# Scoring the means of the squares for two tiles together in the third layer of a four-layer graph network

## The chip, the cores and the metric

The kernel runs on all eight cores of one Trainium2 chip. Every core computes 16 of the 128 graphs by the same program on its own data, and the cores exchange nothing. The metric is the device time in microseconds of the slowest core. Each core has engines that run side by side, each in the order of its own instruction list: TensorE (PE in the profile; PEld is its weight loading), VectorE (DVE), ScalarE (ACT), GpSimd (POOL) and SyncE (SP, which here only starts transfers). They meet through semaphores that the program sets and waits for by hand. Sums of matrix products land in PSUM, everything else lies in SBUF.

## What is computed

Four graph layers run one after the other over 128 graphs of 64 nodes with 128 features each; each layer adds its result to its input and normalises every node's row. The change lies in the third layer:

```python
def _L2_gnn_ref(x, adj, W1, b1, W2, b2, gamma, beta):
    def _layernorm(y, gamma, beta):
        mu = jnp.mean(y, axis=-1, keepdims=True)
        var = jnp.mean(jnp.square(y - mu), axis=-1, keepdims=True)
        return (y - mu) * jax.lax.rsqrt(var + LN_EPS) * gamma + beta
    hi = jnp.einsum('bsh,hk->bsk', x, W1[:H])
    hj = jnp.einsum('bsh,hk->bsk', x, W1[H:])
    h = jax.nn.relu(hi[:, :, None, :] + hj[:, None, :, :] + b1)
    y = jnp.einsum('bijk,kl->bijl', h, W2) + b2
    y = _layernorm(y, gamma, beta)
    return jnp.einsum('bij,bijh->bih', adj, y)

x = _layernorm(x + _L0_gnn_ref(...))   # layer 0: messages of pairs of nodes, twice
x = _layernorm(x + _L1_gnn_ref(...))   # layer 1: attention over the neighbours
x = _layernorm(x + _L2_gnn_ref(...))   # layer 2: above
x = _layernorm(x + _L3_gnn_ref(...))   # layer 3: normalised adjacency
```

So every pair of nodes (i, j) of a graph has a vector y of 128 features. For its layernorm the kernel needs the mean of the squares of the centred y over the features, one number per pair.

## The kernel before

The third layer runs in two parts. The first, which the change touches, goes over 32 tiles (NG * TILES = 2 x 16) of 2048 pairs each, features on the partitions. It gives only the standard deviation of every pair; the second part ("near" in the code, steps NEAR_L0 on) weighs the messages with it.

For each tile four steps hand over to each other:

- VectorE forms the sums of the two nodes' parts (`l2_form`, L1057) in one of four slots of `pairs`. The relu over it is done by VectorE itself for even tiles from 2 on (`l2_clip_dve`, L1063) and by ScalarE for the others (`l2_relu`, L1075).
- TensorE multiplies with the centred second weight (`l2_product(tile, h)`, L1092). A tile is two halves, h = 0 and 1, of two 512-column products each; half h goes to `wide[h]` in PSUM. It waits until the square of the same half of the tile before is done.
- ScalarE squares a half from PSUM to SBUF with the bias added (`l2_square(tile, h)`, L1099).
- TensorE takes the mean over the features (`l2_mean(tile)`, L1111) for all four 512-column pieces of the tile at once: each is a product with a one-column window, written to 32 of the 128 output partitions, in the bank `scores[0]` (half of `side`) for tiles 0 to 15 and `scores[1]` (`sums_b`) for the others.

In the profile each of these 32-bit matrix products is two records: eight records for a tile's products, eight for its means.

The squares have two homes, the halves of `pool_tile`, used in turn (`tile % 2`). A square waits until the means of the tile that had its home are done.

TensorE's list has in one round of its loop: the first half of tile T, the means of tile T-1, the second half of T. ScalarE's has: the square of T's first half, its relu of tile T+2 where that is odd, the square of the second half. Single steps of the second layer's end and of the next stage are put into both lists by the tile's number, behind the second half on TensorE and between the two squares on ScalarE: for instance at tile 3 an exponential, at 6 a turning of weights (L983) and its copy (L993), at 8 the sums of the second layer (L1015, L1017) and, on ScalarE, the square root of its statistics (L773, which VectorE's L1024 and L768 prepare), at 11 to 13 three linear steps (L803, L808), at 17 the standard deviations of the first 16 tiles (L1119), at 22 a second turning and copy. At tiles 1 and 2 TensorE still scores two last tiles of the second layer (L905).

The message layers (the first layer, and the second part of the third) keep their per-node terms in `c_pos` and `c_neg`; the first part of the third layer doesn't use these. The second part writes them again from tile 25 on.

Of the kernel before, what the change touches and what calls it, by code (L numbers as in the profile page):

```python
# [19 lines left out]
ACT = mybir.ActivationFunctionType  # L20
# [5 lines left out]
P = 128  # L26
NB, N, D = 128, 64, 128
# [4 lines left out]
CH = 512  # L32
TILES = 4 * GU
# [16 lines left out]
C_BSELF, C_BNB, C_A1B, C_B1, C_A2, C_A2B, C_B2C, C_EPS = range(8)  # L50
# [24 lines left out]
FORM_ORDER = ([("l1", 0, n) for n in range(DVE_TILES[0])] + [("l1", 1, n) for n in range(EARLY)]  # L75
              + [("l2", 0), ("l2", 1), ("l1", 1, EARLY), ("l2", 2), ("l1", 1, EARLY + 1)]
              + [("l2", tile) for tile in range(3, NG * TILES)])


def form_slot(*form):  # L80
# [53 lines left out]
def maxed_through(s, k=3):  # L134

    return sum(tile[:2] <= (s, k) for tile in NEAR_DVE)
# [40 lines left out]
def after(eng, semaphore, count):  # L177

    if count > 0:
        eng.wait_ge(semaphore, count)  # L180


def program(nc, out, x_nodes, x_feats, adj_cross, adj_diag, adj_nodes_d, adj_rows_d,
# [3 lines left out]
    def sb(name, shape, dt=F32):  # L187
        return ctx.enter_context(nc.sbuf_tensor(name, shape, dt))
# [4 lines left out]
    def sems(prefix, names):  # L193
        return {nm: sem(f"{prefix}_{nm}") for nm in names.split()}

    with ctx:
# [21 lines left out]
        cols = sb("cols", [P, 8])  # L218
# [17 lines left out]
        windows = sb("windows", [P, 4, 4, 160])  # L236
        spread = sb("spread", [P, 2, 4 * CH], BF16)
        parts = sb("parts", [P, 2, PARTS, D], BF16)
        c_pos = sb("c_pos", [P, 4, 2, D])
        c_neg = sb("c_neg", [P, 4, 2, D])  # L240
        a_sb = sb("a_sb", [P, 2, D])
        a_full = sb("a_full", [P, D])
        a_rest = sb("a_rest", [P, D])
# [9 lines left out]
        forms = pairs  # L253
        pool_tile = sb("pool_tile", [P, 2, TILE])
        near_wide_a = pool_tile[:, :, :].rearrange("p z (y c) -> p (z y) c", y=2)
        squares = pool_tile[:, :, :].rearrange("p z (h c) -> p z h c", h=2)
        hs = sb("hs", [P, NG, CH])
        hn = sb("hn", [P, CH])
        p1 = sb("p1", [P, NG, CH])
# [19 lines left out]
        wide = [ctx.enter_context(nc.psum_tensor(f"wide{h}", [P, 2 * CH], F32)) for h in range(2)]  # L279
# [26 lines left out]
        def flat_count(s):  # L306
# [5 lines left out]
        l2 = sems("l2", "staged lin_filled lin_out formed clipped relued y_filled squared scored std_out inverted weighed "  # L312
                        "turned blocks_out summed sum_out")
# [69 lines left out]
        def near_taken(eng, n):  # L383

            tile = SPREADS[n]
            if tile in NEAR_POOL:
                eng.wait_ge(near["copied"], NEAR_POOL.index(tile) + 1)
            else:
                eng.wait_ge(near["maxed"], NEAR_DVE.index(tile) + 1)
# [705 lines left out]

        def l2_square(act, tile, h):
            act.wait_ge(l2["y_filled"], 2 * tile + h + 1)
            after(act, l2["scored"], tile - 1)
            nc.scalar.activation(squares[:, tile % 2, h, :], wide[h][:, :], ACT.Square, bias=cols[:, C_B2C:C_B2C + 1]) \  # L1099
                .then_inc(l2["squared"], 1)  # L1100

        def l2_mean(pe, tile):

            g, t = divmod(tile, TILES)
            pe.wait_ge(l2["squared"], 2 * tile + 2)
            if t == 0:
                pe.wait_ge(l1["cut"], g + 1)
                if g == 1:
                    pe.wait_ge(l1["x_new"], 2)
            for q in range(4):  # L1110
                m = nc.tensor.matmul(scores[g][32 * q:32 * q + 32, :], window_mean[:, 31 - t:63 - t],  # L1111
                                     squares[:, tile % 2, q // 2, (q % 2) * CH:(q % 2 + 1) * CH],
                                     start=(t == 0), stop=(t == TILES - 1))
            m.then_inc(l2["scored"], 1)

# [497 lines left out]
        @block.tensor  # L1613
        def _(pe):
            pe.wait_ge(loaded["w0"], 16)
            for s in range(2):
                near_project(pe, s)
            pe.wait_ge(sel_ready, 1)
            for s in range(NEAR_L0):
                for k in range(4):  # L1620
                    near_pe(pe, s, k)
                    step = 4 * (s - NU - GU - 2) + k - 2
                    if step == 0:
                        near_taken(pe, last_in_bank(2, NEAR_L0))
                    if 0 <= step < 5:
                        l1_lin_pe(pe, 0, step)
            near_weigh(pe, NEAR_L0 - 1, 2)
            near_output(pe, NEAR_L0 - 2)
            near_weigh(pe, NEAR_L0 - 1, 3)
            lin_at = (7, 8, 8, 9, 9)  # L1630
            for pos in range(TILES):
                l1_score(pe, 0, pos)
                if pos == 1:
                    near_gather(pe, NEAR_L0 - 1)
                if pos == 2:
                    near_output(pe, NEAR_L0 - 1)
                if pos == 4:
                    pe.wait_ge(near["x_new"], NEAR_L0)
                    l1_score_c(pe, 0)
                    pe.wait_ge(prep, 7)  # L1640
                    pe.wait_ge(built, 7)
                    nc.tensor.matmul(proj[:, 0:1], rows[0:1, R_B2C, :], ones[0:1, :], start=True, stop=True) \
                        .then_inc(b2c_filled, 1)
                if pos == lin_at[0]:
                    pe.wait_ge(b2c_out, 1)
                for j in range(5):
                    if pos == lin_at[j]:
                        l1_lin_pe(pe, 1, j)
                if pos == 5:
                    pe.wait_ge(l1["c_out"], 1)  # L1650
                    l1_neighbours_pe(pe, 0)
            pe.wait_ge(near["r_out"], NEAR_L0)
            pe.wait_ge(l1["q_out"], 2)
            l1_score_c(pe, 1)
            for pos in range(LATE_POS[0]):
                l1_score(pe, 1, pos)
                if pos == 2:
                    pe.wait_ge(l1["c_out"], 2)
                    turn_weights(pe, l1, 0, misc)
                if pos == 3:  # L1660
                    l1_combine(pe, 0, wide[0][:, 0:CH])
                if pos == 8:
                    l2_lin_pe(pe, 0, 0)
                if pos == 9:
                    l2_lin_pe(pe, 0, 1)
                    l2_lin_pe(pe, 0, 2)
                if pos == 12:
                    l1_neighbours_pe(pe, 1)
            for tile in range(NG * TILES):
                l2_product(pe, tile, 0)  # L1670
                if tile > 0:
                    l2_mean(pe, tile - 1)
                if tile >= NG * TILES - 3:
                    near_spread(pe, NEAR_L0, 8 * NEAR_L0 + 2 * (tile - NG * TILES + 3))
                l2_product(pe, tile, 1)
                if 1 <= tile < 1 + len(LATE_POS):
                    l1_score(pe, 1, LATE_POS[tile - 1])
                if tile == 6:
                    turn_weights(pe, l1, 1, misc)
                if tile == 8:  # L1680
                    pe.wait_ge(l1["cut"], 2)
                    l1_combine(pe, 1, sums_b)
                if 11 <= tile < 14:
                    l2_lin_pe(pe, 1, tile - 11)
                if tile >= NG * TILES - 3:
                    near_spread(pe, NEAR_L0, 8 * NEAR_L0 + 2 * (tile - NG * TILES + 3) + 1)
                if tile == TILES + 6:
                    turn_weights(pe, l2, 0, misc)
                if tile == TILES + 7:
                    l2_sum_pe(pe, 0, misc)  # L1690
                if tile == TILES + 8:
                    pe.wait_ge(l2["sum_out"], 1)
                    near_project(pe, NEAR_L0)
                if tile == TILES + 10:
                    near_project(pe, NEAR_L0 + 1)
            for s in range(NEAR_L0, NEAR):
                for k in range(4):
                    near_pe(pe, s, k)
                    if (s, k) == (NEAR_L0 + 1, 3):
                        pe.wait_ge(near["maxed"], maxed_through(NEAR_L0, 2))  # L1700
                        turn_weights(pe, l2, 1, proj)
                    if (s, k) == (NEAR_L0 + 2, 1):
                        l2_sum_pe(pe, 1, proj)
                    if (s, k) == (NEAR - 2, 3):
                        l3_gather(pe, 0)
                    if (s, k) == (NEAR - 1, 1):
                        l3_output(pe, 0)
            near_weigh(pe, NEAR - 1, 2)
            near_weigh(pe, NEAR - 1, 3)
            near_output(pe, NEAR - 2)  # L1710
            near_gather(pe, NEAR - 1)
            near_output(pe, NEAR - 1)
            l3_gather(pe, 1)
            l3_output(pe, 1)
            l3_gather(pe, 2)
            l3_output(pe, 2)
# [65 lines left out]
```

## Time and profile before

| | us |
|---|---|
| median of 3 runs | 478.3 (477.75 to 479.01) |
| the profiled execution | 478.75 |
| its span on the slowest core | 475.9 |
| spans of the eight cores | 472.6 to 475.9 |

The profile is of the slowest core. It gives each engine's busy time, the groups of instructions by line, and the timeline of one engine; a timeline row that merges several records says how many. Times in it run from the start of the span.

### The profile page before, as it was taken

How to read it: one execution, taken by the hardware profiler on the slowest of the kernel's cores; microseconds unless marked ns; L12 is line 12 of the kernel's file. 1: busy time of each engine (PE TensorE's matmuls, PEld its weight loads, DVE VectorE, ACT ScalarE, POOL GpSimd, SP SyncE). 2: the span in 40 equal slices, each digit the busy share in tenths (PEclk: the TensorE clock that was granted, in tenths of full speed). 3: DMA queues.
4: the chain of work that ended last, by engine and by line, in shares of the span. 5: the costliest groups of instructions: out<-in, count | busy, mean ns of one | idle time of the engine just before them, and what ended most of it. 6: DMA issues, size and time to landing. Idle time of an engine off the chain costs nothing.

```text
span 475.9 us, 7181 instructions; the slowest of 8 cores (472.6 to 475.9 us)
## 1 busy us (share of the span) xinstructions
PE 429.3 (90%) x2578; PEld 156.7 (33%) x2578; DVE 386.8 (81%) x394; ACT 263.9 (55%) x473; POOL 229.1 (48%) x317
## 2 busy tenths in 40 slices
PE   3789999999979799788999899999999998998882
PEld 2233333333322242223233333333333233332331
DVE  5899999999998988879799461887544489998886
ACT  3157665555643367677586486677666633453323
POOL 2678888888962778890041000001033015798451
PEclk9999999999999799799999999999999999999995
DMA  3740000000000000000000000000000000000001
GB/s 101 210 121 12 15 11 12 15 10 17 11 9 1 1 1 1 1 0 1 0 1 0 0 1 1 1 1 0 0 3 12 3 10 10 9 12 14 1 1 44
DMA packets 12489, 8.05 MB, mean 17 GB/s; under 512 B 10272, under 2 KB 11296, under 8 KB 12456
## 3 DMA queue, kind: packets, MB, share of 16 engines
q1 hardware_dynamic: 11672, 6.20, 5.0%
q0 software_dynamic: 352, 1.08, 0.7%
q8 instruction: 20, 0.33, 0.3%
q10 hardware_dynamic: 432, 0.33, 0.3%
q14 instruction: 13, 0.11, 0.1%
HBM read 4.72 MB, written 0.52 MB: 11 GB/s over the span
## 4 chain that ended last, share of the span: by engine, by line
PE 62%; POOL 11%; DVE 10%; ACT 7%; issue 5%; DMA 3%; SPq 1%; POOLq 0%; ACTq 0%; DVEq 0%
PE wide L1092 21%; PE sums_b L457 12%; DVE pairs L608 5%; PE wide L410 5%; PE sums_b L1111 3%; PE side L1111 3%; POOL pool_tile L888 3%; PE side L410 2%; POOL pool_tile L432 2%; DMA spread<-parts 2%; PE sums_b L905 2%; PE side L905 2%; ACT pool_tile L1099 2%; PE misc L376 1%; DVE pairs L876 1%
## 5 line engine op out<-in xcount | busy, mean ns | idle before, releaser
L608 DVE TENSOR_TENSOR pairs<-wide,c_neg 128x1024 f32<-128x1024 f32 x130 | 153.9, 1215 | 7.6 <-PE wide L410 6.3
L1092 PE MATMUL wide<-pairs,w 128*128 128x512 f32 x256 | 121.3, 608 | 1.3 <-ACT pairs L1075 1.3
L457 PE MATMUL sums_b<-pairs,windows 128*32 128x512 f32 x768 | 102.3, 605 | 0.9 <-DVE pairs L608 0.7
L1057 DVE TENSOR_TENSOR pairs<-p,q 128x2048 f32<-128x2048 f32 (+1 forms) x33 | 73.5, 2245 | 34.6 <-PE wide L1092 24.6
L1099 ACT ACTIVATE pool_tile<-wide,cols 128x1024 f32<-128x1024 f32 x64 | 71.0, 1114 | 39.6 <-PE wide L1092 39.0
L608 DVE TENSOR_TENSOR pairs<-side,c_neg 128x1024 f32<-128x1024 f32 x46 | 56.1, 1219 | 17.5 <-PE side L410 17.3
L1092 PEld LDWEIGHTS wide<-pairs,w 128*128 128x128 f32 x256 | 45.0, 189 | 69.4 <-issue 64.1
L410 PE MATMUL wide<-spread,sel 64*128 64x512 bf16 x280 | 52.1, 391 | 8.0 <-DVE pairs L608 7.2
L559 ACT ACTIVATE r_sb<-sums_b,block_of 128x128 f32<-128x128 f32 x92 | 26.2, 368 | 40.6 <-PE sums_b L457 40.6
L432 POOL TENSOR_TENSOR pool_tile<-pool_tile,c_pos 128x1024 f32<-128x1024 f32 x16 | 37.9, 2368 | 15.3 <-ACT pool_tile L422 15.3
L876 DVE TENSOR_TENSOR pairs<-p,wide 128x2048 f32<-128x2048 f32 x19 | 42.3, 2278 | 1.0 <-ACT wide L846 1.0
L888 POOL TENSOR_TENSOR pool_tile<-p,q 128x2048 f32<-128x2048 f32 x11 | 39.7, 3622 | 6.0 <-PE side L905 5.1
L1134 POOL TENSOR_TENSOR weights<-inv_rows,adj_rows 128x512 f32<-128x512 f32 x2 | 2.6, 1288 | 79.8 <-DVE inv_rows L1128 79.8
L641 POOL TENSOR_TENSOR a_full<-a_sb,rows 128x128 f32<-128x128 f32 x23 | 14.4, 625 | 54.3 <-ACT a_sb L533 54.2
L1075 ACT ACTIVATE pairs<-pairs 128x2048 f32<-128x2048 f32 x16 | 30.4, 1902 | 1.2 <-DVE pairs L1057 1.2
L566 ACT COPY rt_sb<-misc 128x128 f32<-128x128 f32 x24 | 6.3, 264 | 43.7 <-PE misc L474 43.7
L410 PEld LDWEIGHTS wide<-spread,sel 64*128 64x128 bf16 x280 | 12.4, 94 | 54.1 <-DVE pairs L608 37.0
L653 POOL TENSOR_TENSOR r_half<-r_sb 128x256 f32<-128x256 f32 x23 | 16.8, 729 | 23.2 <-issue 21.9
L457 PEld LDWEIGHTS sums_b<-pairs,windows 128*32 128x32 f32 x768 | 15.6, 108 | 32.9 <-issue 24.5
L410 PE MATMUL side<-spread,sel 64*128 64x512 bf16 x104 | 20.5, 392 | 5.7 <-DMA spread<-parts 3.8
L893 ACT ACTIVATE pool_tile<-pool_tile 128x2048 f32<-128x2048 f32 x11 | 21.0, 1908 | 3.5 <-POOL pool_tile L888 3.5
L1063 DVE TENSOR_SCALAR pairs<-pairs 128x2048 f32<-128x2048 f32 x15 | 20.4, 1363 | 0.5
(199 smaller groups left out, 577.5 us busy)
## 6 DMA issues: line engine op xcount, KB each, us to landing
spread<-parts SPq DMA_DIRECT2D x142, 16.0 KB
w<-in_mats SPq DMA_DIRECT2D x1, 768.0 KB, 11.3
rows<-in_row_pack SPq DMA_DIRECT2D x1, 640.0 KB, 7.8
adj_rows<-in_adj_rows_d POOLq DMA_DIRECT2D x1, 512.0 KB, 5.2
adj_loops<-in_adj_diag POOLq DMA_DIRECT2D x1, 512.0 KB, 5.8
x<-in_x_nodes SPq DMA_DIRECT2D x1, 512.0 KB, 9.0
x_t<-in_x_feats SPq DMA_DIRECT2D x1, 384.0 KB, 7.1
adj_blocks<-in_adj_cross SPq DMA_DIRECT2D x1, 320.0 KB, 6.7
```

Source lines behind the costliest of these rows:

```text
L410: m = nc.tensor.matmul(near_bank(n)[:, h * CH:(h + 1) * CH], sel[of_half, b, :], spread[of_half, s % 2, k * CH:(k + 1) * CH], start=True, ...
L432: nc.gpsimd.tensor_tensor(at, at, c_pos[:, s % 4].unsqueeze(2).to_broadcast([P, 2, 4, D]), ALU.add) \
L457: m = nc.tensor.matmul(near_sums[32 * q:32 * q + 32, :], windows[:, s % 4, q, 32 * k:32 * k + 32], pairs[:, pairs_slot(s, k), at * CH:(at ...
L559: m = nc.scalar.activation(r_sb[:, e, :], near_sums[:, e * D:(e + 1) * D], ACT.Copy, scale=block_of[:, e:e + 1])
L608: nc.vector.tensor_tensor(pairs[:, pairs_slot(s, k), b * 2 * CH:(b + 1) * 2 * CH].rearrange("p (h i d) -> p h i d", h=2, d=D), near_bank(n ...
L876: nc.vector.tensor_tensor(tile_out(forms[:, form_slot("l1", g, n), :]), a, c, ALU.max).then_inc(l1["formed"], 1)
L888: nc.gpsimd.tensor_tensor(tile_out(pool_tile[:, m % 2, :]), a, c, ALU.subtract).then_inc(l1["pooled"], 1)
L1057: nc.vector.tensor_tensor(out_of[:, rows_of], a[:, rows_of], c[:, rows_of], ALU.add) \
L1075: nc.scalar.activation(slot, slot, ACT.Relu).then_inc(l2["relued"], 1)
L1092: m = nc.tensor.matmul(wide[h][:, c * CH:(c + 1) * CH], w[:, W2C, :], forms[:, form_slot("l2", tile), (2 * h + c) * CH:(2 * h + c + 1) * C ...
L1099: nc.scalar.activation(squares[:, tile % 2, h, :], wide[h][:, :], ACT.Square, bias=cols[:, C_B2C:C_B2C + 1]) \
L1111: m = nc.tensor.matmul(scores[g][32 * q:32 * q + 32, :], window_mean[:, 31 - t:63 - t], squares[:, tile % 2, q // 2, (q % 2) * CH:(q % 2 + ...
```

## The change

The means of two tiles are taken behind each other, behind the first half of every even tile: `means_behind(T)` gives (T-2, T-1) for even T from 2 to 24 and nothing for odd T below 24; from 25 on it gives (T-1,), as before. These are 12 pairs, tiles 0 to 23. So that a square needn't wait for means that come later, squares of tiles below 24 (`PAIRED`) have three homes in turn: the two halves of `pool_tile` and, as the third, the 2048 columns of `c_pos` and `c_neg`, which are now the two halves of one tensor `c_both`. Their place and size stay. From tile 24 on two homes are used in turn. A square waits for the means of the tile that had its home last (`square_before`).

```diff
+PAIRED = TILES + 8
+
+def square_slot(tile):
+    return tile % 3 if tile < PAIRED else tile % 2
+
+def square_before(tile):
+    return max([-1] + [t for t in range(tile) if square_slot(t) == square_slot(tile)])
+
+def means_behind(tile):
+    if tile > PAIRED:
+        return (tile - 1,)
+    return (tile - 2, tile - 1) if tile >= 2 and tile % 2 == 0 else ()
...
-        c_pos = sb("c_pos", [P, 4, 2, D])
-        c_neg = sb("c_neg", [P, 4, 2, D])
+        c_both = sb("c_both", [P, 2, 4, 2, D])
+        c_pos, c_neg = c_both[:, 0], c_both[:, 1]
...
-        squares = pool_tile[:, :, :].rearrange("p z (h c) -> p z h c", h=2)
+        squares = [pool_tile[:, z, :] for z in range(2)] + [c_both[:, :].rearrange("p z s b d -> p (z s b d)")]
+
+        def squares_of(tile, at, width):
+            return squares[square_slot(tile)][:, at:at + width]
...
         def l2_square(act, tile, h):
             act.wait_ge(l2["y_filled"], 2 * tile + h + 1)
-            after(act, l2["scored"], tile - 1)
-            nc.scalar.activation(squares[:, tile % 2, h, :], wide[h][:, :], ACT.Square, bias=cols[:, C_B2C:C_B2C + 1]) \
+            after(act, l2["scored"], square_before(tile) + 1)
+            nc.scalar.activation(squares_of(tile, 2 * h * CH, 2 * CH), wide[h][:, :], ACT.Square, bias=cols[:, C_B2C:C_B2C + 1]) \
...
                 m = nc.tensor.matmul(scores[g][32 * q:32 * q + 32, :], window_mean[:, 31 - t:63 - t],
-                                     squares[:, tile % 2, q // 2, (q % 2) * CH:(q % 2 + 1) * CH],
+                                     squares_of(tile, q * CH, CH),
...
             for tile in range(NG * TILES):
                 l2_product(pe, tile, 0)
-                if tile > 0:
-                    l2_mean(pe, tile - 1)
+                for scored in means_behind(tile):
+                    l2_mean(pe, scored)
```

On TensorE, from the means of tile 4 to the beginning of the second layer's sums behind tile 8, the list had these instructions. `wide<-pairs,w` is a product, two to a half tile; `window_mean` marks means, four to a tile; `ident,weights` is the turning behind tile 6.

```order
L1111 MATMUL side<-pool_tile,window_mean 32x512 x4
L1092 MATMUL wide<-pairs,w 128x512 x4
L1111 MATMUL side<-pool_tile,window_mean 32x512 x4
L1092 MATMUL wide<-pairs,w 128x512 x2
L983 MATMUL misc<-ident,weights 128x128 x4
L1092 MATMUL wide<-pairs,w 128x512 x2
L1111 MATMUL side<-pool_tile,window_mean 32x512 x4
L1092 MATMUL wide<-pairs,w 128x512 x4
L1111 MATMUL side<-pool_tile,window_mean 32x512 x4
L1092 MATMUL wide<-pairs,w 128x512 x2
L1015 MATMUL sums_b<-n_full,w_blocks 64x128 x2
```

The same stretch now; lines are 24 higher, and `c_both` is the third home:

```order
L1135 MATMUL side<-pool_tile,window_mean 32x512 x4
L1135 MATMUL side<-c_both,window_mean 32x512 x4
L1116 MATMUL wide<-pairs,w 128x512 x2
L1007 MATMUL misc<-ident,weights 128x128 x4
L1116 MATMUL wide<-pairs,w 128x512 x6
L1135 MATMUL side<-pool_tile,window_mean 32x512 x8
L1116 MATMUL wide<-pairs,w 128x512 x2
L1039 MATMUL sums_b<-n_full,w_blocks 64x128 x2
```

The means of tiles 4 and 5, and of 6 and 7, stand together. Behind the turning, the two halves of tile 7 and the first half of tile 8 now follow each other; the means of tile 6, which stood between the halves of tile 7, stand behind them.

On TensorE around the three linear steps (L803, L808) behind tiles 11 to 13, before:

```order
L1092 MATMUL wide<-pairs,w 128x512 x2
L803 MATMUL side<-ident,xs 128x128 x4
L1092 MATMUL wide<-pairs,w 128x512 x2
L1111 MATMUL side<-pool_tile,window_mean 32x512 x4
L1092 MATMUL wide<-pairs,w 128x512 x2
L808 MATMUL side<-xt,w 128x512
L1092 MATMUL wide<-pairs,w 128x512 x2
L1111 MATMUL side<-pool_tile,window_mean 32x512 x4
L1092 MATMUL wide<-pairs,w 128x512 x2
L808 MATMUL misc<-xt,w 128x512
L1092 MATMUL wide<-pairs,w 128x512 x2
L1111 MATMUL side<-pool_tile,window_mean 32x512 x4
```

And now:

```order
L1116 MATMUL wide<-pairs,w 128x512 x6
L827 MATMUL side<-ident,xs 128x128 x4
L1116 MATMUL wide<-pairs,w 128x512 x2
L1135 MATMUL side<-pool_tile,window_mean 32x512 x4
L1135 MATMUL side<-c_both,window_mean 32x512 x4
L1116 MATMUL wide<-pairs,w 128x512 x2
L832 MATMUL side<-xt,w 128x512
L1116 MATMUL wide<-pairs,w 128x512 x4
L832 MATMUL misc<-xt,w 128x512
L1116 MATMUL wide<-pairs,w 128x512 x2
L1135 MATMUL side<-pool_tile,window_mean 32x512 x8
```

Between the second and the third linear step stand only the two halves of tile 13, with no means. The lists of the other engines keep their instructions and their order.

## Rows read from the trace of the kernel before

**Rows 1.** The page: span, TensorE's busy time, the last chain by line.
```profile
span 475.9 us, 7181 instructions; the slowest of 8 cores (472.6 to 475.9 us)
...
PE 429.3 (90%) x2578; PEld 156.7 (33%) x2578; DVE 386.8 (81%) x394; ACT 263.9 (55%) x473; POOL 229.1 (48%) x317
...
PE wide L1092 21%; PE sums_b L457 12%; DVE pairs L608 5%; PE wide L410 5%; PE sums_b L1111 3%; PE side L1111 3%; POOL pool_tile L888 3%; PE side L410 2%; POOL pool_tile L432 2%; DMA spread<-parts 2%; PE sums_b L905 2%; PE side L905 2%; ACT pool_tile L1099 2%; PE misc L376 1%; DVE pairs L876 1%
```

**Rows 2.** Busy time by stage: the 32 tiles of the third layer's first part.
```profile
core 7: us, PE busy (x) PEld busy (x) DVE busy (x) ACT busy (x) POOL busy (x), PEclk, DMA share, GB/s
218.50:386.50 168.00, 163.58 (x615) 58.47 (x612) 111.66 (x77) 111.45 (x113) 16.71 (x13) 1.00 0.01 2
```

**Rows 3.** TensorE's timeline, tiles 15 to 18: start, duration, engine, line, names, records.
```profile
305.34 1.06 PE L1111 MATMUL side<-pool_tile,window_mean 128*32 128x512 f32 x8
306.33 3.70 PE L1092 MATMUL wide<-pairs,w 128*128 128x512 f32 x8
309.96 1.06 PE L1111 MATMUL sums_b<-pool_tile,window_mean 128*32 128x512 f32 x8
310.96 3.70 PE L1092 MATMUL wide<-pairs,w 128*128 128x512 f32 x8
314.62 1.07 PE L1111 MATMUL sums_b<-pool_tile,window_mean 128*32 128x512 f32 x8
315.62 0.70 PE L1092 MATMUL wide<-pairs,w 128*128 128x512 f32 x1
```

**Rows 4.** Timelines of TensorE's weight loads and products, short stretches of tiles 7 and 8.
```profile
257.91 0.19 PEld L1092 LDWEIGHTS wide<-pairs,w 128*128 128x128 f32 x1 [0.24 <-issue]
258.34 0.19 PEld L1092 LDWEIGHTS wide<-pairs,w 128*128 128x128 f32 x1 [0.24 <-issue]
...
260.49 0.59 PE L1092 MATMUL wide<-pairs,w 128*128 128x512 f32 x1
261.01 0.64 PE L1111 MATMUL side<-pool_tile,window_mean 128*32 128x512 f32 x4
...
261.46 0.61 PE L1111 MATMUL side<-pool_tile,window_mean 128*32 128x512 f32 x4
262.01 0.70 PE L1092 MATMUL wide<-pairs,w 128*128 128x512 f32 x1
```

**Rows 5.** TensorE's timelines behind the third layer's tiles: two sets of sums together.
```profile
387.81 1.92 PE L457 MATMUL sums_b<-pairs,windows 128*32 128x512 f32 x16
389.67 0.39 PE L410 MATMUL wide<-spread,sel 64*128 64x512 bf16 x2
...
388.27 0.13 PEld L457 LDWEIGHTS sums_b<-pairs,windows 128*32 128x32 f32 x4 [0.30 <-issue]
```

**Rows 6.** ScalarE's timeline, tiles 16 to 18; idle time and its end in brackets.
```profile
308.36 1.11 ACT L1099 ACTIVATE pool_tile<-wide,cols 128x1024 f32<-128x1024 f32 x1 [1.79 <-PE wide L1092]
310.07 1.12 ACT L1099 ACTIVATE pool_tile<-wide,cols 128x1024 f32<-128x1024 f32 x1 [0.60 <-PE wide L1092]
311.08 1.90 ACT L1075 ACTIVATE pairs<-pairs 128x2048 f32<-128x2048 f32 x1
312.88 0.68 ACT L1119 ACTIVATE std_rows<-side,cols 128x512 f32<-128x512 f32 x1
313.45 2.36 ACT L1099 ACTIVATE pool_tile<-wide,cols 128x1024 f32<-128x1024 f32 x2
```

**Rows 7.** TensorE's timeline, tiles 7 and 9: products behind L983 and L1017, then means.
```profile
254.18 1.88 PE L1092 MATMUL wide<-pairs,w 128*128 128x512 f32 x4
256.38 1.07 PE L1111 MATMUL side<-pool_tile,window_mean 128*32 128x512 f32 x8 [0.32 <-ACT pool_tile L1099]
...
266.98 1.88 PE L1092 MATMUL wide<-pairs,w 128*128 128x512 f32 x4
270.57 1.07 PE L1111 MATMUL side<-pool_tile,window_mean 128*32 128x512 f32 x8 [1.72 <-ACT pool_tile L1099]
...
276.20 1.12 PE L1092 MATMUL wide<-pairs,w 128*128 128x512 f32 x2
```

## The prediction

> **What bounds the kernel now.** The page comes first: TensorE is busy for 90% of a span of 475.9 us, and the chain that ended last runs through the product line L1092 for 21% of it, the largest share of any line [rows 1]. Then the table by stage, for the stretch in which the third layer's 32 tiles run: of its 168.00 us TensorE is busy for 163.58, VectorE for 111.66 and ScalarE for 111.45, at a granted clock of 1.00, the 2.4 GHz level [rows 2]. So this stage is TensorE's. VectorE and ScalarE each have a third of it free, and a microsecond that TensorE saves here ends the stage a microsecond earlier, unless ScalarE, which stands between two TensorE steps, becomes late.
>
> TensorE's timeline then shows the beat of an undisturbed tile: four products in eight records, then the tile's means in eight, and the next tile 4.63 us later (305.34 to 309.96; the products from 306.33 take 3.63 of it, the means from 309.96 to 310.96 take 1.00) [rows 3]. With the records taken one by one, this beat splits. Weight loads of products follow each other every 0.43 us (257.91, 258.34), so eight records are worth 3.44. The first product after means takes 0.70 instead of 0.59 us, 0.10 more. The last product starts at 260.49 and the means at 261.01, 0.09 later than a ninth product would. Of the means' four column groups, two rounds run one behind the other: 261.01, then 261.46, then the next product at 262.01, so the second round costs 0.55 instead of 0.43 [rows 4]. Changing from products to means and back therefore costs 0.10 + 0.09 + about 0.14 = 0.33 us per tile.
>
> **The change part by part.** It removes no record: 256 product records and 256 mean records stay. It removes changes between the two shapes: for tiles 0 to 23 the means of tiles T-2 and T-1 stand behind the first half of every even tile T, and odd tiles have none. That is 12 changes there and back fewer.
>
> What a pair costs is seen behind the third layer, where the trace has two sets of the same shape (128*32, 512 columns) behind each other: 16 records from 387.81, the next instruction at 389.67, that is 1.86 us against 2 x 1.00 [rows 5]. Two tiles of products without means between them cost 0.10 + 16 x 0.43 + 0.09 = 7.07. Together 8.93 us for two tiles, against 2 x 4.63 = 9.26: **0.33 us per pair, at most 12 x 0.33 = 4.0 us.** In that pair the second set's weights (388.27) load while the first set's second round runs, over the same 128 rows of the array. The Trainium skill, TensorE: Matmul & The Clock Gate, section "Part 3: Packing small matmuls — row/col tiling", says that a weight load overlaps running matmuls only where the row group differs. By that the second tile's means would cost a full 1.00 again and a pair would save only the 0.19 of the products' two ends; the row at 388.27 speaks against it.
>
> What can take the 0.33 back is ScalarE, whose order does not change while TensorE reaches its waits earlier. I walk two waits, with s the first product of a run. A square starts 2.03 us after s for the first half and 3.74 for the second (306.33 to 308.36 and 310.07) and takes 1.11 to 1.12; a relu starts 1.01 behind it and blocks 1.80 (311.08 to 312.88) [rows 3, 6].
> First, the second half of an odd tile T waits for the last square of T-1. Before, a set of means stood in between; now only the 1.72 us of T's first half do. The square is through at s + 2.03 + 1.12 = s + 3.15, and a hand-over between engines takes 0.05 (the first half's last product ends at 306.33 + 0.10 + 3 x 0.43 + 0.59 = 308.31, its square starts at 308.36): s + 3.20. The products it releases are due at s + 0.10 + 8 x 0.43 = s + 3.54. Room: 0.34 us, of which a weight load takes 0.19 [rows 3, 4, 6].
> Second, the second set of a pair waits for the last square of the odd tile, which stands on ScalarE behind the relu of tile T+2: s + 3.74 + 1.01 + 1.80 + 1.12 + 0.05 = s + 7.72. It is due at s + 7.07 + 0.86 = s + 7.93. Room: 0.21 us, of which its load takes 0.13 [rows 5, 6]. Both hold, narrowly. Squares never wait for their home: with three homes the tile that used it three tiles earlier is scored before the square is due, and behind tile 24 only two homes are needed again.
>
> Where ScalarE does something else between the two squares of a tile, the room is gone. Such tiles are:
> - Tile 6 (copy of the turned weights). Today the means of tile 6 start at 256.38 after 0.32 us of waiting. Now tile 7's second half stands there and waits for the same square until 256.38. From there: 0.10 + 8 x 0.43 + 0.09 = 3.63 and a pair, 1.86, end at 261.87 against 262.01 today. The pair saves 0.14 [rows 4, 7]. The same pattern stands at tiles 12 (ScalarE waits for a linear step) and 22 (second copy), so three times 0.14.
> - Tile 8 (ScalarE waits for the second layer's statistics). Today TensorE waits 1.72 us until 270.57. Now tile 9's second half waits until then; 3.63 + 1.86 end at 276.06 against 276.20: 0.14, and the wait stays as long [rows 7].
> - Tile 17: the standard deviations (0.57 from 312.88 to 313.45) stand between relu and square, so the pair's second set is released at s + 7.72 + 0.57 = s + 8.29 instead of 7.93 and ends at s + 9.29; today it ends at 315.62, s + 9.29 [rows 3, 6]. Nothing is saved.
> The two steps put behind tiles 1 and 2 (late scores of the second layer) only come earlier by what the pairs save.
>
> The sum: seven pairs at 0.33 = 2.3, four at 0.14 = 0.6, one at 0: **2.9 us**. What this could cost elsewhere I put at nothing: VectorE's and ScalarE's instructions are the same and in the same order, the third home is the same space that the message layers' terms had, and everything from tile 24 on keeps its order and starts from TensorE, so it moves forward whole.
>
> The profiled execution took 478.75 us, 2.85 more than its span; 478.75 - 2.9 = 475.85. The median of the runs shown is 478.3, 0.45 lower, so the forecast for a median is **475.4 us**. A measurement of this kernel tells about 0.3%, 1.4 us, from no change.
>
> **The rivals.**
> The second set does not hide its load. Then seven pairs save 0.19, the four of 0.14 nothing: 1.3 us, 477.0. For it: only the page's rule. Against it: the row of 387.81.
> ScalarE's room is not there. The walks leave 0.08 and 0.15 us after the loads; a square, relu or hand-over that is some tenths later gives the second set its stall, and most pairs lose what they gain: 0 to 0.8 us saved, about 477.9. For it: two narrow rooms, of one ScalarE stretch in one tile. Against: both are walked with the durations of this trace, which repeat within 0.01.
> The same handing over makes it slower: an odd tile's second half waits for the square of the tile before, with one half tile instead of one and a set of means as cover. From a lateness of 0.34 + 0.33 us on, each of 12 pairs costs more than it saves; at 0.9 us it is 12 x (0.90 - 0.67) = 2.8 slower, 481.1. Against it: ScalarE is free there (idle before the square, 0.60 and 1.79 us [rows 6]).
> More than forecast: where TensorE waits for ScalarE anyway, the earlier start passes on and the wait shrinks; all 12 pairs then give 0.33: 474.3.
>
> **How the numbers follow.** Forecast 475.4 (474.8 to 476.2): 0.68. All pairs whole, 474.3: 0.13. Load not hidden, 477.0: 0.07. Room gone, 477.9: 0.09. Slower: 0.03. The range goes from 474.2, the 4.0 us of all pairs, to 477.2, the rival with the load; it leaves out the last two cases, 0.12. Faster by over 0.3%: the first two, 0.81, and of the load rival a little, 0.82; within 0.3%: the rest of the rivals, 0.15; slower 0.03.
>
> **What would show it.** In the profile after, a plain pair of tiles should take 8.93 us, with a set of 16 mean records in 1.86 and 16 product records in 7.07; tile 7's second half should wait about half a microsecond and tile 9's about 1.9 for ScalarE; the stretch from the first product to the last mean should be 2.9 us shorter, and what follows as long as before. The forecast is wrong if the plain pair takes 9.1 or more (the row at 387.81 does not carry over, or ScalarE is late: then TensorE shows idle time before the pair's second half or before an odd tile's second products), or if a part of the gain is lost behind the stage.

## The result and the profile after

The changed kernel takes 475.65 us (median of five runs) against 478.3: ratio 0.9941, interval 0.992 to 0.9961, that is 1.9 to 3.8 us faster. One of the five took 500.48 us, with two cores at a granted clock of 0.91 and 0.92; the ratios here leave such slow runs out, and the median of the other four is 475.37. In a second series the changed kernel took 475.39 against 478.22, ratio 0.993 (0.9905 to 0.9955). The forecast was 475.4.

The page of the kernel after, answering to [rows 1], and its busy time by stage, answering to [rows 2] (here from the first product of the 32 tiles to the end of the last means, and from there to the end of the span):

```profile
span 473.6 us, 7179 instructions; the slowest of 8 cores (469.6 to 473.6 us)
...
PE 425.4 (90%) x2578; PEld 158.0 (33%) x2578; DVE 386.2 (82%) x394; ACT 262.9 (56%) x473; POOL 229.1 (48%) x317
...
PE wide L1116 20%; PE sums_b L481 12%; DVE pairs L632 8%; PE wide L434 5%; PE side L1135 3%; PE sums_b L1135 3%; POOL pool_tile L912 3%; DVE pairs L900 2%; PE side L434 2%; POOL pool_tile L456 2%; PE sums_b L929 2%; DMA rows<-in_row_pack 2%; PE side L832 1%; PE misc L400 1%; ACT pool_tile L1123 1%
```

```profile
219.09:383.36 164.27, 160.21 (x614) 60.04 (x610) 109.90 (x75) 109.27 (x110) 16.68 (x13) 1.00 0.01 2
383.36:473.60 90.24, 72.46 (x508) 28.70 (x508) 79.63 (x129) 33.74 (x102) 52.15 (x95) 0.94 0.05 13
```

The same two stretches of the kernel before:

```profile
218.50:385.65 167.15, 163.26 (x614) 58.42 (x610) 110.90 (x76) 110.66 (x110) 16.71 (x13) 1.00 0.01 2
385.65:475.90 90.25, 72.04 (x508) 28.28 (x508) 79.63 (x129) 33.69 (x102) 52.13 (x95) 0.94 0.05 13
```

The tiles take 164.27 instead of 167.15 us, 2.88 less; TensorE's busy time in them falls by 3.05. What follows takes 90.24 instead of 90.25. So the whole gain comes from the tiles, and nothing of it is lost behind them. (The profiled slowest core started its tiles 0.59 us later than the one before, which is why the spans differ by only 2.3.)

TensorE's timeline after, tiles 16 to 22, answering to [rows 3]:

```profile
304.83 7.13 PE L1116 MATMUL wide<-pairs,w 128*128 128x512 f32 x16
311.90 1.06 PE L1135 MATMUL sums_b<-pool_tile,window_mean 128*32 128x512 f32 x8
313.12 1.06 PE L1135 MATMUL sums_b<-c_both,window_mean 128*32 128x512 f32 x8 [0.16 <-ACT c_both L1123]
314.12 7.13 PE L1116 MATMUL wide<-pairs,w 128*128 128x512 f32 x16
321.19 1.92 PE L1135 MATMUL sums_b<-pool_tile,window_mean 128*32 128x512 f32 x16
323.04 7.13 PE L1116 MATMUL wide<-pairs,w 128*128 128x512 f32 x16
```

A plain pair takes 323.04 - 314.12 = 8.92 us, 7.07 for sixteen product records and 1.85 for sixteen records of means. The pair of tiles 16 and 17 takes 314.12 - 304.83 = 9.29 with a wait for ScalarE ahead of its second set. The weight loads of the plain pair's means, and ScalarE's instructions ahead of them (answering to [rows 5] and [rows 6]):

```profile
321.18 0.16 PEld L1135 LDWEIGHTS sums_b<-pool_tile,window_mean 128*32 128x32 f32 x8 [0.76 <-issue]
321.83 0.37 PEld L1135 LDWEIGHTS sums_b<-pool_tile,window_mean 128*32 128x32 f32 x8 [0.49 <-ACT pool_tile L1123]
```

```profile
317.86 1.11 ACT L1123 ACTIVATE pool_tile<-wide,cols 128x1024 f32<-128x1024 f32 x1 [0.60 <-PE wide L1116]
318.87 1.90 ACT L1099 ACTIVATE pairs<-pairs 128x2048 f32<-128x2048 f32 x1
320.67 1.11 ACT L1123 ACTIVATE pool_tile<-wide,cols 128x1024 f32<-128x1024 f32 x1
```

The second set's weights load at 321.83, while the first set's matmuls run, and its load does wait for ScalarE: the square that starts at 320.67 ends at 321.78. The matmuls behind it are not late, as the 1.85 shows: the loads for the first four of them take 0.13, to 321.96, and these matmuls start at 322.07. Only 0.11 us of the room on which the pair rests is left.

Where ScalarE was late before, tiles 7 and 9 (answering to [rows 7]):

```profile
256.05 3.70 PE L1116 MATMUL wide<-pairs,w 128*128 128x512 f32 x8 [0.32 <-ACT pool_tile L1123]
259.68 1.92 PE L1135 MATMUL side<-pool_tile,window_mean 128*32 128x512 f32 x16
261.53 1.98 PE L1116 MATMUL wide<-pairs,w 128*128 128x512 f32 x4
...
270.10 3.70 PE L1116 MATMUL wide<-pairs,w 128*128 128x512 f32 x8 [1.72 <-ACT c_both L1123]
...
275.59 0.70 PE L1116 MATMUL wide<-pairs,w 128*128 128x512 f32 x1
```

Both waits are as long as before, but now stand ahead of the odd tile's second half. From the release on, 261.53 - 256.05 = 5.48 and 275.59 - 270.10 = 5.49, against 262.01 - 256.38 = 5.63 and 276.20 - 270.57 = 5.63 before [rows 4, 7]: 0.15 and 0.14 saved.

### The profile page after: what moved, and what is told of

Read it like the earlier page. It is cut to its first block, busy times and chain, and to the rows that moved or that the text cites. A ratio compares the mean times of both kernels' runs of the same rounds, so it can differ in the third digit from the quotient of the medians.

```text
span 473.6 us, 7179 instructions; the slowest of 8 cores (469.6 to 473.6 us)
## 1 busy us (share of the span) xinstructions
PE 425.4 (90%) x2578; PEld 158.0 (33%) x2578; DVE 386.2 (82%) x394; ACT 262.9 (56%) x473; POOL 229.1 (48%) x317
## 4 chain that ended last, share of the span: by engine, by line
PE 60%; DVE 14%; POOL 11%; ACT 7%; issue 6%; DMA 2%; POOLq 0%; ACTq 0%; DVEq 0%
PE wide L1116 20%; PE sums_b L481 12%; DVE pairs L632 8%; PE wide L434 5%; PE side L1135 3%; PE sums_b L1135 3%; POOL pool_tile L912 3%; DVE pairs L900 2%; PE side L434 2%; POOL pool_tile L456 2%; PE sums_b L929 2%; DMA rows<-in_row_pack 2%; PE side L832 1%; PE misc L400 1%; ACT pool_tile L1123 1%
## 5 line engine op out<-in xcount | busy, mean ns | idle before, releaser
L632 DVE TENSOR_TENSOR pairs<-wide,c_both 128x1024 f32<-128x1024 f32 x130 | 153.8, 1215 | 7.9 <-PE wide L434 6.8
L1116 PE MATMUL wide<-pairs,w 128*128 128x512 f32 x256 | 119.3, 605 | 3.7 <-ACT c_both L1123 1.7
L632 DVE TENSOR_TENSOR pairs<-side,c_both 128x1024 f32<-128x1024 f32 x46 | 56.1, 1219 | 17.1 <-PE side L434 17.0
L1123 ACT ACTIVATE pool_tile<-wide,cols 128x1024 f32<-128x1024 f32 x48 | 53.2, 1115 | 28.9 <-PE wide L1116 28.7
L456 POOL TENSOR_TENSOR pool_tile<-pool_tile,c_both 128x1024 f32<-128x1024 f32 x16 | 37.9, 2369 | 14.5 <-ACT pool_tile L446 14.3
L1123 ACT ACTIVATE c_both<-wide,cols 128x1024 f32<-128x1024 f32 x16 | 17.8, 1113 | 8.4 <-PE wide L1116 8.3
```

What stands on the lines that cost most here:

```text
L456: nc.gpsimd.tensor_tensor(at, at, c_pos[:, s % 4].unsqueeze(2).to_broadcast([P, 2, 4, D]), ALU.add) \
L632: nc.vector.tensor_tensor(pairs[:, pairs_slot(s, k), b * 2 * CH:(b + 1) * 2 * CH].rearrange("p (h i d) -> p h i d", h=2, d=D), near_bank(n ...
L1116: m = nc.tensor.matmul(wide[h][:, c * CH:(c + 1) * CH], w[:, W2C, :], forms[:, form_slot("l2", tile), (2 * h + c) * CH:(2 * h + c + 1) * C ...
L1123: nc.scalar.activation(squares_of(tile, 2 * h * CH, 2 * CH), wide[h][:, :], ACT.Square, bias=cols[:, C_B2C:C_B2C + 1]) \
```

## The experiments

The theory: going from products to means and back costs TensorE 0.33 us, a pair does it once for two tiles, and ScalarE's order decides where that arrives. The rivals: the homes bring the gain; the second set pays its own loads; ScalarE has no room. Times are medians of all runs of a kernel, the ratio is to the kernel before on the same chip. The last column is TensorE's stretch from the first product to the start of tile 31's means in the profiled run: 166.08 before (218.50 to 384.58), 163.20 after (219.09 to 382.29).

| kernel | us | ratio (interval) | stretch |
|---|---|---|---|
| homes only | 478.31 | 0.9999 (0.9987 to 1.0012) | 166.10 |
| pairs, two homes | 474.79 | 0.9925 (0.991 to 0.994) | 163.19 |
| changed kernel, standard deviations later | 475.0 (one run) | | 162.82 |
| 11 pairs behind odd tiles | 473.78 | 0.9907 (0.9894 to 0.992) | 161.91 |
| triples | 474.31 (one run) | | 162.41 |
| 15 pairs behind odd tiles | 473.88 | 0.9919 (0.9903 to 0.9936) | 161.63 |
| the same, square root later | 473.18 | 0.9899 (0.9882 to 0.9916) | 160.67 |
| the same, relu ahead at tile 3 | 472.48 | 0.9873 (0.9846 to 0.9899) | 160.86 |

**Homes without pairs.** The changed kernel with the old place of the means:

```diff
 def means_behind(tile):
-    if tile > PAIRED:
-        return (tile - 1,)
-    return (tile - 2, tile - 1) if tile >= 2 and tile % 2 == 0 else ()
+    return (tile - 1,) if tile > 0 else ()
```

> Three homes for the squares as in the changed kernel, but the means of every tile alone behind the first half of the next one, as before. Theory (the gain comes from taking two tiles' means behind each other, the homes cost and give nothing): 478.3 us, 4.63 us per plain tile, the stretch from the first product to the last tile's means 166.1 us as before. Rival (a part of the gain comes from squares that needn't wait for their home): 475.7 to 477, and less idle time of ScalarE.

It takes 478.31, ratio 0.9999, and the stretch is 166.10 as before. TensorE's timeline of this kernel, tiles 16 and 17:

```profile
305.36 3.70 PE L1114 MATMUL wide<-pairs,w 128*128 128x512 f32 x8
308.99 1.07 PE L1133 MATMUL sums_b<-pool_tile,window_mean 128*32 128x512 f32 x8
309.98 3.70 PE L1114 MATMUL wide<-pairs,w 128*128 128x512 f32 x8
```

The beat is the old one (309.98 - 305.36 = 4.62). The third home gives nothing by itself.

**Pairs without the third home.**

```diff
 def square_slot(tile):
-    return tile % 3 if tile < PAIRED else tile % 2
+    return tile % 2
```

> The changed kernel's 12 pairs, but two homes for the squares as before (the square of tile T waits for the means of T-2). The first square of every even tile then waits until the first means of the pair are done, about 0.4 us longer than for its engine; it is due only when the next tile's first half is to start, some 1.5 us later. Theory (the third home is not needed): 475.7, plain pairs 8.93 us. Rival (the third home is what lets the pairs be, as ScalarE has no room): about 478, with idle time of TensorE at every odd tile's products.

It takes 474.79, and the stretch is 163.19 against the changed kernel's 163.20. ScalarE's timeline shows the wait for the home, and TensorE's timeline shows that it delays nothing there:

```profile
318.97 1.10 ACT L1123 ACTIVATE pool_tile<-wide,cols 128x1024 f32<-128x1024 f32 x1
320.68 1.12 ACT L1123 ACTIVATE pool_tile<-wide,cols 128x1024 f32<-128x1024 f32 x1 [0.60 <-PE sums_b L1135]
```

```profile
312.42 7.13 PE L1116 MATMUL wide<-pairs,w 128*128 128x512 f32 x16
319.48 1.92 PE L1135 MATMUL sums_b<-pool_tile,window_mean 128*32 128x512 f32 x16
321.34 1.12 PE L1116 MATMUL wide<-pairs,w 128*128 128x512 f32 x2
```

The square at 320.68 waits 0.60 us until the first of the two sets (319.48) has read its home. TensorE needs the half of `wide` that this square frees only one half tile later. A pair takes 321.34 - 312.42 = 8.92. So the pairs alone make the gain, and the third home is not needed for it.

**The step at tile 17.**

```diff
-                if tile == TILES + 1:
+                if tile == TILES + 2:
                     l2_std(act, 0)
```

> The changed kernel with the first 16 tiles' standard deviations taken one tile later on ScalarE (tile 18, which has no relu). Theory (tile 17's step between relu and square eats the gain of pair 16, 17): that pair takes 8.93 instead of 9.29 us and the stretch of the tiles is 0.36 us shorter than in the changed kernel. Rival (the pair loses its gain by the change of the target bank): 9.29 as in the changed kernel.

TensorE, tiles 16 to 18:

```profile
304.47 7.13 PE L1116 MATMUL wide<-pairs,w 128*128 128x512 f32 x16
311.54 1.07 PE L1135 MATMUL sums_b<-pool_tile,window_mean 128*32 128x512 f32 x8
312.42 1.04 PE L1135 MATMUL sums_b<-c_both,window_mean 128*32 128x512 f32 x8
313.39 1.13 PE L1116 MATMUL wide<-pairs,w 128*128 128x512 f32 x2
```

The pair takes 313.39 - 304.47 = 8.92 instead of 9.29 and the stretch is 0.38 shorter (162.82 against 163.20). The pair lost its gain to ScalarE's order, not to the change of bank.

**Triples.** Means of three tiles behind the first half of every third tile; the standard deviations taken at tile 18.

```diff
-    return (tile - 2, tile - 1) if tile >= 2 and tile % 2 == 0 else ()
+    return (tile - 3, tile - 2, tile - 1) if tile >= 3 and tile % 3 == 0 else ()
```

> Three homes; the means of three tiles behind each other, behind the first half of tiles 3, 6, 9, up to 24 (16 changes of shape fewer than before instead of 12); the first 16 tiles' standard deviations are taken at tile 18 instead of 17, as their last means now come there. Theory (the room on ScalarE decides): where an odd tile and the tile behind it stand with no means in between, as 19 and 20, the square behind ScalarE's relu is released 1.01 + 1.80 + 1.12 + 0.05 = 3.98 us after the square of the first half starts, but the products that wait for it are due 3.39 us after: 0.6 us of idle time ahead of the second half of tile 20, and about 13.8 us for tiles 18 to 20 instead of 24 x 0.43 + 0.19 + 3 x 0.86 + 0.14 = 13.23. The pairs of the changed kernel need 13.39 for three tiles. Rival (only the number of changes of shape counts): 13.2 with no idle time.

TensorE, from tile 18's second half on:

```profile
311.72 7.13 PE L1116 MATMUL wide<-pairs,w 128*128 128x512 f32 x16
319.43 3.70 PE L1116 MATMUL wide<-pairs,w 128*128 128x512 f32 x8 [0.58 <-ACT pool_tile L1123]
323.06 1.92 PE L1135 MATMUL sums_b<-pool_tile,window_mean 128*32 128x512 f32 x16
324.80 1.04 PE L1135 MATMUL sums_b<-c_both,window_mean 128*32 128x512 f32 x8
325.77 0.70 PE L1116 MATMUL wide<-pairs,w 128*128 128x512 f32 x1
```

The wait is there, 0.58 us ahead of tile 20's second half, at the place and of the size expected. Three tiles take 325.77 - 311.72 = 14.05, more than the 13.8 expected and more than three single tiles, 3 x 4.63 = 13.89. The expectation had added the idle time, which counts from the end of the last product, to a sum of start times. That leaves out 0.15 (without a wait the product would start at 311.72 + 0.10 + 16 x 0.43 = 318.70, and the last one ends at 318.85), and the first product behind the wait takes 0.70 instead of 0.59, as behind means, 0.10 more in the beat. Sixteen changes of shape fewer are not better than twelve where the set of means was also ScalarE's cover. That the triples' stretch is still 0.79 shorter than the changed kernel's comes from the wait of 1.72 at tile 9, which the first two sets of a triple fill: counted from the first product, the triple of tiles 6 to 8 alone saves 1.82 us against the kernel before.

**Pairs behind odd tiles.**

```diff
 def means_behind(tile):
-    if tile > PAIRED:
+    if tile >= PAIRED or tile == 1:
         return (tile - 1,)
-    return (tile - 2, tile - 1) if tile >= 2 and tile % 2 == 0 else ()
+    return (tile - 2, tile - 1) if tile % 2 == 1 else ()
```

> Three homes; pairs of means behind the first half of odd tiles instead of even ones: tiles 1 and 2, 3 and 4, up to 21 and 22, 11 pairs; tiles 0, 23 and the later ones alone. The square behind ScalarE's relu is then the second half of the tile that has the means in it, and the second set of a pair is that of an even tile, which has no relu before it. Theory (0.33 us per pair; a wait for ScalarE is shortened by the first set of means where that stands ahead of the waiting second set): 11 x 0.33 = 3.6, and of the waits of before 0.32 at tile 6, 0.86 of 1.72 at tile 8, 0.14 at tile 12, 0.32 at tile 22 are filled, 5.3 in all: 473.0. Rival (only the number of pairs counts): 474.7. Rival (even tiles are the only ones with room): 476 or more.

It takes 473.78, and the stretch is 4.17 shorter than before instead of the 5.3 expected; one pair less than in the changed kernel, and 1.29 us more gained. TensorE at tile 9, and at tile 5:

```profile
266.47 1.06 PE L1135 MATMUL side<-pool_tile,window_mean 128*32 128x512 f32 x8
268.26 1.06 PE L1135 MATMUL side<-c_both,window_mean 128*32 128x512 f32 x8 [0.72 <-ACT c_both L1123]
269.26 7.13 PE L1116 MATMUL wide<-pairs,w 128*128 128x512 f32 x16
...
237.07 5.42 PE L1116 MATMUL wide<-pairs,w 128*128 128x512 f32 x12
243.16 1.96 PE L1116 MATMUL wide<-pairs,w 128*128 128x512 f32 x4 [0.67 <-ACT pool_tile L1123]
```

At tile 9 the wait is 0.72 instead of 1.72, since tile 7's means run inside it. What was missed is tile 5, whose products wait 0.67 for ScalarE: from 237.07 to 243.16 are 6.09 us for 12 x 0.43 + 0.10 = 5.26, so 0.83 of the missing 1.1 lies there. The two pairs around the linear steps of tiles 11 to 13 also give less, by the starts on TensorE 0.28 and 0.14 instead of 0.47 and 0.33.

**Fifteen pairs.** Pairs behind all odd tiles, and two homes from tile 23 on:

```diff
-    return tile % 3 if tile < PAIRED else tile % 2
+    return tile % 3 if tile < PAIRED - 1 else (tile - PAIRED + 1) % 2
...
-    if tile > PAIRED:
-        return (tile - 1,)
-    return (tile - 2, tile - 1) if tile >= 2 and tile % 2 == 0 else ()
+    if tile == 1:
+        return (0,)
+    return (tile - 2, tile - 1) if tile % 2 == 1 else ()
```

> Pairs of means behind the first half of every odd tile from 3 to 31 (15 pairs, tiles 1 to 30); three homes for the squares of tiles 0 to 22, two for the others. Theory: four pairs more than the 11 behind odd tiles, of which those of tiles 23, 24 and 29, 30 give 0.33 each, while tiles 25 and 27 have copies of the next stage on ScalarE (0.68) and now wait for a home: about 0.35 of idle time ahead of the products behind them, so nothing there. In all 0.8 less than the 11 pairs: 473.0. Rival (each pair gives 0.33): 472.4. Rival (the late tiles lose as ScalarE's copies delay the next stage): 474 or more.

473.88, not told apart from the 11 pairs; the stretch is 0.28 shorter, not 0.8. The waits behind tiles 25 and 27 came as expected:

```profile
349.66 1.98 PE L1116 MATMUL wide<-pairs,w 128*128 128x512 f32 x4 [0.33 <-ACT pool_tile L1123]
...
359.84 3.70 PE L1116 MATMUL wide<-pairs,w 128*128 128x512 f32 x8 [0.33 <-ACT pool_tile L1123]
```

Counted by the starts on TensorE against those of the kernel before, the four late pairs give 0.32, -0.09, -0.10 and 0.14 us. So the two waits cost a little more than their pairs give, and the last pair gives less than 0.33. Behind the means of tiles 28 to 31 stand half-array products of the next stage (64*128), so there TensorE changes shape with or without a pair: the products ahead of them take 1.92 us in both kernels, and only the 0.14 of the shorter second set (0.86 instead of 1.00) is left.

**The square root behind the second square.** On top of the 15 pairs:

```diff
-                if tile == 8:
-                    norm_std(act, 1, 1)
...
                 l2_square(act, tile, 1)
+                if tile == 8:
+                    norm_std(act, 1, 1)
```

> As the 15 pairs behind odd tiles, and at tile 8 ScalarE takes the square root of the second layer's statistics behind the second half's square instead of ahead of it. Theory (TensorE's wait at tile 9 is ScalarE standing at the square root for VectorE's sums, with a finished half tile behind it in the queue): the 0.72 us of idle time that the odd pairs leave there goes, no new wait in its place as the square of tile 9's second half is released 1 us before it is due; 0.8 less: 472.2. Rival (the statistics are on the path by themselves, through the staging at tile 10): the same time as without the move, with the wait at tile 10 or 11.

The stretch is 0.96 shorter and the time 473.18. TensorE at tile 9, without a wait:

```profile
266.34 1.06 PE L1135 MATMUL side<-pool_tile,window_mean 128*32 128x512 f32 x8
267.22 1.04 PE L1135 MATMUL side<-c_both,window_mean 128*32 128x512 f32 x8
268.19 7.13 PE L1116 MATMUL wide<-pairs,w 128*128 128x512 f32 x16
```

ScalarE still stands for VectorE's sums, but now with no finished half tile behind it. The wait of 1.72 us of the kernel before was one of order.

**The relu ahead at tile 3.** On top of the last:

```diff
                 if tile == 3:
                     l1_exp(act, 1)
+                    l2_relu(act, 5)
...
-                if relu_next and tile < 4:
+                if relu_next and tile < 3:
```

> As the 15 pairs behind odd tiles with the square root behind the second square, and at tile 3 ScalarE takes the relu of tile 5 ahead of the square of the second half instead of behind it (as it does from tile 4 on). With means ahead of tile 3's second half that square starts later, and relu and tile 4's first square behind it keep tile 5's products waiting (0.67 us). Theory: VectorE's sums of tile 5 are done about 0.6 us before that square starts, so the relu moves ahead by about 0.6; tile 5's products wait about 0.2 us instead of 0.67, the stretch of the tiles is 160.2 instead of 160.67, the time 472.7 against 473.2. Rival (the exponential at tile 3 is what makes ScalarE late): no change of the wait.

The wait moved instead of going: tile 5 no longer waits, but tile 4's second half now does, for tile 3's second square, which stands behind the relu.

```profile
235.27 3.70 PE L1116 MATMUL wide<-pairs,w 128*128 128x512 f32 x8
239.78 3.70 PE L1116 MATMUL wide<-pairs,w 128*128 128x512 f32 x8 [0.81 <-ACT pool_tile L1123]
```

The stretch is 160.86, 0.19 longer than without the move. The expectation was wrong in its place: it looked at the products behind the relu and not at those behind the square that the relu overtook. The measured 472.48 is no evidence for the move: its interval overlaps that of the kernel above, and the stretch which the move touches became longer. Both are faster than the changed kernel, which beside this version was run again:

> The changed kernel again, on the same chip as the version above, so that both stand beside each other: 2.6 to 3.0 us faster than before, and 2 to 3 us slower than the version above.

475.39 against 472.48, 2.9 us apart on the same chip, as expected.

## Why the prediction was right, point by point

**The bound.** TensorE's stage, and a microsecond saved there is one at the end: 2.88 us less in the tiles, 0.01 less behind them.

**The price of a change of shape, 0.33.** A plain pair was put at 8.93 and takes 8.92. The split into 0.10, 0.09 and 0.14 was argued from the rows (of the 0.14, the second round's 0.55 instead of 0.43 gives only 0.12; the first round, 0.45 long, gives the other 0.02); the runs show the sum, not each part. A rival that the prediction does not name is that the hand-overs by semaphore cost the time and not the change between products and means. The rows speak against it: the sixteen product records of a plain pair are four half tiles, each with a wait of its own, and take 0.10 + 16 x 0.43 + 0.09 like one run; the second set has a wait of its own too, and follows the first without a gap.

**The second set's load.** The row of the later stage [rows 5] carried over: sixteen records in 1.85, their second half's weights loading during the first half. The rival in which the second set pays 1.00 is out. By a sentence of the Trainium skill (TensorE: Matmul & The Clock Gate, "Part 3: Packing small matmuls — row/col tiling"), weight loads overlap running matmuls "only when row_grp differs", so this load would not; the trace differs, with the load at 321.83 inside matmuls that run from 321.19 over the same 128 rows, and the measurement decides.

**ScalarE's room, 0.21 us less a load of 0.13.** It held, and tile 17 shows its size: the standard deviations put 0.57 us more into ScalarE's order and cost that pair 0.37, so about 0.2 was free. The triples show what the means cover: with none between an odd tile and the next, TensorE stands idle for 0.58 us.

**The pairs in which ScalarE does something else.** Tiles 7 and 9 saved 0.15 and 0.14 (5.48 and 5.49 against 5.63), the pair with the standard deviations nothing (9.29, as walked), and moving that step gave its 0.37 back. The sum of 2.9 met 2.88, and term by term: counted from the first product to the second half of every even tile, the seven pairs put at 0.33 saved 0.25 to 0.37 each, 2.29 together, the four put at 0.14 saved 0.13 to 0.18 each, 0.61 together, and the twelfth 0.00. The lowest of the seven is the pair of tiles 4 and 5. There ScalarE has an exponential at tile 3, which the prediction's list leaves out, and its next steps come late: the square of tile 4's first half ends at 244.28, tile 5's first weights load at 244.39, and the run of sixteen product records takes 7.15 us instead of 7.07. That the exponential is the cause was not tested by itself.

**What was said inexactly.** The waits of tiles 7 and 9 were announced as half a microsecond and 1.9; the profile shows 0.32 and 1.72. The announced figures were counted from when the next product could have started, the profile counts from the end of the last one, 0.16 later. The term in the sum does not depend on it. The third home was described as what keeps squares from waiting; the run with two homes shows that such a wait is 0.60 us and costs nothing.

**The rival with whole pairs, 474.3,** in which the waits shrink as TensorE comes earlier, was wrong for even tiles: ScalarE's lateness came from work that TensorE itself releases, so it moved along. It takes the other place of the pair, behind odd tiles, to let the first set fill a wait.

## What to carry to other kernels

Where an engine changes between two shapes of work, read the price of the change from the start times of single records, and look for one place in the trace where two sets already stand together: that row, not the busy time, gives the gain. Then walk the waits that the removed interleaving had covered, with the start-to-start times of the engine that feeds them; a set of work between two waits is cover, and how many sets go together and on which side they stand matters as much as the number of changes saved. More room for buffers is worth a run without it.

## What the runs showed of the hardware that was not expected

Weights for a 32-column group load while matmuls over the same 128 rows, and by the code in the same four column groups, are still running: a load that had waited for ScalarE until 321.83 did not delay its matmuls, since 16 records still took 1.85 us. Going from the 128*128 shape to 128*32 and back cost 0.33 to 0.34 us (2 x 4.63 - 8.92 = 0.34), once per pair, whether both sets read `pool_tile` (314.12 to 323.04) or one of them `c_both` (323.04 to 331.96): 8.92 each time, and 8.92 with two homes.
